# Windowed attention in a fused eight-layer kernel: two value blocks change places with score blocks in TensorE's order

**Profile.** One profiled execution on the slowest core, in us unless ns is written; L12 is line 12 of the kernel. 1 busy time (PEld: TensorE's weight loads), 2 busy tenths in 40 slices (PEclk: granted clock), 3 DMA queues, 4 the chain that ended last, 5 costly groups with the idle time before them and its releaser, 6 DMA issues. The chain is left out here.

```text
span 8086.1 us, 238265 instructions
## 1 busy us (share of the span) xinstructions
PE 6855.1 (85%) x89449; PEld 3959.4 (49%) x89449; DVE 6089.8 (75%) x13229; ACT 2874.3 (36%) x5767; POOL 3687.9 (46%) x4646
## 2 busy tenths in 40 slices
PE   4999999999977565787876899999999999999997
PEld 2666666666642222253343454545555545555553
DVE  7777777777775669696884777777777877777776
ACT  2111111111125132413213455554555554555554
POOL 0333333333310000030201777777777777777774
PEclk7999999999988776898987999999999999999999
DMA  0000000000000000000002222222222222222222
GB/s 21 1 0 0 0 0 0 0 1 0 1 6 1 0 15 0 0 1 0 1 1 93 83 67 74 72 70 71 73 70 74 71 75 73 73 71 72 71 70 72
DMA packets 213313, 292.27 MB, mean 36 GB/s; under 512 B 27872, under 2 KB 193280, under 8 KB 206592
## 3 DMA queue, kind: packets, MB, share of 16 engines
q1 hardware_dynamic: 212224, 277.76, 11.4%
HBM read 235.94 MB, written 13.66 MB: 31 GB/s over the span
## 5 line engine op out<-in xcount | busy, mean ns | idle before, releaser
L2915 POOL TENSOR_TENSOR big<-big 128x512 f32<-128x512 f32 x776 | 1076.6, 1414 | 62.5 <-DMA big<-norms 51.2
L834 POOL TENSOR_TENSOR big<-big 128x128 f32<-128x128 f32 x1024 | 415.3, 406 | 1339.9 <-DVE big L780 1339.5
L600 ACT ACTIVATE banks<-banks 128x128 f32<-128x128 f32 x1024 | 268.3, 262 | 1823.8 <-DVE banks L763 1823.8
L2270 PE MATMUL banks<-hidden,big 128*128 128x256 f32 x3104 | 791.8, 399 | 117.9 <-DVE big L2739 47.7
L1954 POOL TENSOR_TENSOR big<-big 128x448 f32<-128x448 f32 (+10 forms) x160 | 142.5, 891 | 1625.9 <-DVE weights_odd L1818 1553.9
L2332 PE MATMUL banks<-big,hidden 128*32 128x512 f32 x6144 | 793.2, 612 | 0.0
L489 PE MATMUL banks<-big 128*128 128x256 f32 x2050 | 732.6, 440 | 61.7 <-ACT big L574 59.4
L2311 PE MATMUL banks<-big 32*32 32x64 f32 (+1 forms) x49152 | 600.5, 225 | 193.6 <-issue 193.5
L2270 PEld LDWEIGHTS banks<-hidden,big 128*128 128x128 f32 x3104 | 575.5, 194 | 379.2 <-DVE big L2739 137.2
L2311 PEld LDWEIGHTS banks<-big 32*32 32x32 f32 x49152 | 519.1, 104 | 433.7 <-issue 433.4
L334 PE MATMUL banks<-big,weights_even 128*128 128x512 f32 (+5 forms) x1056 | 504.1, 670 | 248.5 <-DVE big L1086 45.1
(11 more groups left out here) (361 smaller groups left out, 14422.7 us busy)
## 6 DMA issues: line engine op xcount, KB each, us to landing
big<-norms SPq DMA_DIRECT2D x776, 128.0 KB, 2.9
big<-qk SPq DMA_DIRECT2D x50, 512.0 KB, 4.5
big<-vo SPq DMA_DIRECT2D x25, 1024.0 KB, 5.7
small<-tables SPq DMA_DIRECT2D x196, 128.0 KB, 2.3
weights_odd<-ffn SPq DMA_DIRECT2D x25, 537.5 KB, 5.7
big<-tables SPq DMA_DIRECT2D x98, 128.0 KB, 2.2
weights_even<-tables SPq DMA_DIRECT2D x98, 128.0 KB, 2.9
hidden<-big SPq DMA_DIRECT2D x171, 64.0 KB, 2.4
```

Of the source, the lines that this page charges most:

```text
L834: nc.gpsimd.tensor_tensor(full(u["kS"][s % 2]), full(S), by(u["ko_c"]), ALU.mult).then_inc(*e.did(("kS", s)))
L2270: mm = self.nc.tensor.matmul(bank[:, n * QTOK:(n + 1) * QTOK], u["w" + name.lower()][:, (2 * g + n) * P:(2 * g + n + 1) * P], u["xs"][:, a ...
L2915: self.nc.gpsimd.tensor_tensor(x, x, u["norms"][:, n, g].unsqueeze(1).broadcast_to([P, 2, QTOK]), ALU.mult).then_inc(*e.did(("scaled", f, ...
```

**Starting point.**

- time, median of 3 runs: 8101.09 us (8098.16 to 8102.05)
- span of the profiled execution: 8086.1 us (its own launch time is not listed apart)
- TensorE matmul busy: 6855.1 us (85%), 89449 matmul records and as many weight loads
- VectorE busy: 6089.8 us (75%)
- ScalarE busy: 2874.3 us (36%)
- GpSimd busy: 3687.9 us (46%)
- instruction queue q8: 683 packets, 11.19 MB
- score matmuls, line 2311: 600.5 us busy, 49152 records
- value matmuls, line 2332: 793.2 us busy, 6144 records
- stretch 4467 to 7900 us, the local layer: TensorE busy 3131.98 of 3433.00 us, granted clock 0.98

**Computes.**

```python
DIM = 128; DEPTH = 6; HEADS = 16; DIM_HEAD = 64; WINDOW = 32
def local_attention(q, k, v):              # each window sees itself and the one before
    bk2, bv2 = look(bk), look(bv)
    sim = einsum('bhwie,bhwje->bhwij', bq, bk2) * QK_SCALE
    sim = where(mask, -finfo.max, sim)
    return einsum('bhwij,bhwje->bhwie', softmax(sim, -1), bv2)
def attn_layer(x, Wqkv, qs, ksc, Wo):
    q, k, v = split(x @ Wqkv, 3, -1)
    q = rotary(l2norm(q) * qs); k = rotary(l2norm(k) * ksc)
    return local_attention(q, k, v) @ Wo
def ffn_layer(x, g, bln, W1, b1, W2, b2):
    a, gate = split(layernorm(x) * g + bln @ W1 + b1, 2, -1)
    return a * gelu(gate) @ W2 + b2
for i in range(6):
    x = attn_layer(shift_tokens(x), ...) + x
    x = ffn_layer(shift_tokens(x), ...) + x
```

**Modification.** In the first half of a phase TensorE issues value blocks 2 and 3 behind score blocks 0 and 1 instead of behind the last Q projection. ScalarE copies value blocks 0, 1 and 2 out directly behind the square of K 3, and block 3 behind the inverse of K. The waits ahead of the copies follow: in phase 0 the copy of block 0 waits for the first half of the last phase's attention, and only the copy of block 3 waits for its second half.

```diff
@@ local_tensor @@
             t.value(f, 0, 1)
             t.score_masks(f, 0)
             t.score(f, 0, 0)
+            t.value(f, 0, 2)
             t.score(f, 0, 1)
+            t.value(f, 0, 3)
             t.score(f, 0, 2)
             t.score(f, 0, 3)
             t.sums(f, "K")
@@
             t.project(f, "Q", 1)
             t.project(f, "Q", 2)
             t.project(f, "Q", 3)
-            t.value(f, 0, 2)
-            t.value(f, 0, 3)
             t.value(f, 1, 0)
             t.score_masks(f, 1)
             t.sums(f, "Q")
@@ LocalScalar.keep_value @@
         if win == 0:
-            if jj or f == 0:
+            if f == 0 and jj == 0:
+                act.wait_ge(*e.after("attended", QUARTERS - 1, 0, back=1))
+            elif jj:
                 act.wait_ge(*e.after("attended", (f - 1) % QUARTERS, 1))
             else:
                 act.wait_ge(*e.after("attended", f - 1, 0))
+        if f == 0 and jj == 0 and win == 3:
+            act.wait_ge(*e.after("attended", QUARTERS - 1, 1))
         act.wait_ge(*e.after("value", f, jj, win))
@@ local_scalar @@
             a.square(f, "K", 2)
             a.exps((f - 1) % QUARTERS, 1)
             a.square(f, "K", 3)
+            a.keep_value(f, 0, 0)
+            a.keep_value(f, 0, 1)
+            a.keep_value(f, 0, 2)
             a.square(f, "Q", 0)
             a.inverse(f, "K")
-            a.keep_value(f, 0, 0)
-            a.keep_value(f, 0, 1)
+            a.keep_value(f, 0, 3)
             a.square(f, "Q", 1)
             a.attention(f)
             a.square(f, "Q", 2)
             a.square(f, "Q", 3)
-            a.keep_value(f, 0, 2)
             a.exps(f, 0)
-            a.keep_value(f, 0, 3)
```

**Forecast.** Instruction supply was taken to starve TensorE's score runs, with VectorE and GpSimd limiting the gain: 1.3 us in phases 0 and 2, 0.7 in phase 1, 3.3 a turn, 24 turns, 79 us, 8101 to 8022 us; range 7950 to 8090.

**After the run.** Change in run time: -0.35%.

The changed kernel takes 8069.0 us (8062.29 to 8074.11, 5 runs), the kernel before 8098.16 us beside it: ratio 0.9965, 95% interval 0.9953 to 0.9978, some 28 us faster. The spans of the profiled executions are 8067.1 and 8086.1 us. The prediction had the direction and a range that holds the time, but 79 us of gain where 28 came.

What follows compares the result with a forecast made beforehand.

Steps and rivals of the forecast that it cites:

- The pause is one of instruction supply, and spreading the scores removes it: Local layer's score runs: 187.5 us of idle come from slow instruction packets; two value blocks moved in fill the pauses.
- The score run takes no longer than before: First half of each phase: scores stretch over about 2 us with TensorE working, so score sums come at the same time.
- Of the 1.9 us that vanish behind it, 1.3 us are kept: Ahead of the second half: the blocks' 1.9 us vanish, but VectorE's lowering and GpSimd's folds allow only about 1.3 us earlier.
- Phase 3 breaks even: Phase 3: no gain, as the packet boundary (151, then 105) would bring the pause back behind the scores.
- 1.3 us in phase 2 and 0.7 in phase 1, where VectorE sets the pace: Gains per phase: 1.3 us in phase 2, only 0.7 in phase 1, because VectorE sets the pace in phase 1.
- The rival, a pause that stays whole and a time of 8159 us: Score run: supply stays short, key sums 1.9 us later, VectorE passes on 0.6, 96 times, 58 us slower; slower chance 0.10.

**Why the prediction had the direction and missed the size.**

The mechanism held. What failed is the sum of what each phase keeps of the freed time: 3.3 us a turn were forecast, 0.73 were measured, and the terms of phases 2 and 3 missed most.

**The pause is one of instruction supply, and spreading the scores removes it: right in phases 0 to 2.** The prediction said that TensorE's unexplained idle time of about 2 us in each phase's run of 256 small score matmuls comes from instructions that arrive in packets of about 128 matmuls with their loads, each 3.5 us apart. The waits of that kind on the score line fell from 187.5 us to 8.3 over the local layer. In the kernel before, all 96 pauses over 1 us end 1.19 to 1.58 us after a packet of the instruction queue has landed. The places go by the count of instructions: in phase 3 a pause lies before matmul record 311 of the phase in three different orders of the work and before record 185 in two of them, and 56 idle instructions ahead of phase 2 gave phase 2 a pause of 1.96 us in its key sums that it had not had. The Trainium skill (Runtime: NRT & Kernel Launch, "Instruction fetch mechanics") says that an engine's instruction memory is refilled in blocks of 256 instructions; by that rule, the trace agrees with the block, as from record 185 to 311 of phase 3 there are 126 matmuls, 126 weight loads and 5 other instructions. The same section calls the cost of such a boundary mostly hidden; here it is not, and the measurement decides: 187.5 us were lost in the scores, where 128 matmuls and their loads are issued in 1.48 us.

**The score run takes no longer than before: nearly right.** It was to be as long with two value blocks as with the pause; from the first masks to the key sums it is 0.24, 0.33, 0.12 and 0.0 us longer in the four phases, 0.68 us a turn.

**Of the 1.9 us that vanish behind it, 1.3 us are kept: wrong.** This term was mis-sized: 1.98 us a phase were freed and 0.92 lost again before the query sums, so 1.06 stayed on TensorE there. The two value blocks had covered the chain from the last query projection over ScalarE's square to GpSimd's folds, ahead of which GpSimd still had an addition of 1.28 us. With the blocks gone TensorE waits 0.84 us for the folds, and the stretch from the masks to the query sums is 0.92 us longer in every one of the 96 phases, 3.67 us of the 7.91 us a turn that the moved blocks free. The prediction had named the folds and allowed 0.6 us. VectorE's wait for the query sums fell from 1.40 to 0.50 us in the mean, and to nothing in phase 1. With only the folds put ahead of the addition the changed kernel took 8033.75 us, 0.3% less again, and phases 0, 2 and 3 got 0.7 to 1.1 us shorter while phase 1 got 1.1 longer; the same edit in the kernel before gave a ratio of 0.9989.

**Phase 3 breaks even: wrong in the sum, right in the place.** It was foreseen that the packet boundary brings the pause back behind the scores there, and the stretch from the first masks to the second did stay the same length (15.38 and 15.35 us). But the wait for GpSimd comes on top there too, and I left it out: phase 3 is 0.90 us longer, 22 us over 24 turns.

**1.3 us in phase 2 and 0.7 in phase 1, where VectorE sets the pace: wrong, and the largest miss.** Phase 1 gained 1.20 us and phase 2 lost 0.23, as its start grew by 1.04 us: TensorE reached its fourth key projection (K 3) earlier and waited 2.53 us instead of 1.91 for VectorE, which was still busy with phase 1's FFN normalisation. Behind the longer wait the granted clock was 0.67 in the mean instead of 0.77, which took another 0.41 us and which the prediction put at nothing. I discounted phase 1 and gave phase 2 its full gain, where the two share one limit. With that normalisation cut to 8 of 512 columns in both kernels this clock was 1.00, phases 1 and 2 gained 2.89 us together instead of 0.97, and the change was worth 63 us instead of 28.

**The rival, a pause that stays whole and a time of 8159 us**, came true in phase 3 alone, where the pause is found again in the key sums (1.65 us in the mean, 2.04 before).

The main cause of the measured outcome: the pause did go in three phases of four, about 1.9 us each, but most of what was freed behind it went into other waits. Per turn 7.91 us were freed; 3.67 went to a new wait for GpSimd's folds, 2.03 to the key sums, where phase 3 keeps its pause, 1.15 to the starts, nearly all of it VectorE's wait and the lower clock in phase 2, and 0.68 to the longer score run, while the second half gave 0.34; 0.73 us remained, 18 us in the profiles and 28 in the timed runs. By phase the prediction had 1.3, 0.7, 1.3 and 0 us of gain; 0.66, 1.20, -0.23 and -0.90 were measured. The first and the third were each shown by a run that removed them (26 and 35 us more gain); the second by its fixed places. The removals give back less than the sizes of the waits: the wait for the folds is 3.67 us a turn, and without it a turn was 1.78 us shorter, nothing of it in phases 1 and 2 together. Both removals together were not run, nor was ScalarE's new order of copies tried by itself.

**What to carry to other kernels.**

Before work is moved away from a place, ask what it was hiding there: the blocks behind the last projection covered a chain of 2.4 us over two other engines, which showed next to no wait in the profile until they left. Where TensorE issues hundreds of tiny matmuls, look for idle time of the kind "issue" and count records between its places; if they are equally spaced whatever the work, spread large matmuls between the small ones, and check each loop phase by itself, since the boundary falls differently in each. Gains of neighbouring phases that share one limiting engine are to be summed over the pair, not per phase.

**What the runs showed of the hardware.**

- TensorE's pauses for instructions lie at fixed counts of its instructions, in phase 3 126 matmul records with their weight loads apart, and all 96 long ones of the kernel before end 1.19 to 1.58 us after a packet of the instruction queue has landed. In phase 3, record 311 is passed 7.8 to 8.1 us after the masks in three orders of the work, so the supply, not the work, sets that time.
- The granted clock can fall after a wait of some 2 us. Between 4470 and 7900 us the kernel before has 39 stretches at the lower level, 133 us together, and the changed kernel 21, 79 us. Each of the 21 begins within 1.6 us of the end of a TensorE wait of 1.7 to 2.6 us, 18 of them at the start of phase 2 and 3 at the pause in phase 3. What the stretches that went are worth was not measured.
- A wait on a semaphore that stands high already is not free on TensorE: 56 such instructions held it for 5.62 us, 0.10 us each, and start 0.11 us apart in the trace.
- GpSimd's place in a chain can matter at a busy share of 46%: with two operations in another order, the changed kernel was 0.3% faster and the kernel before 0.1%.
